# Expert stages of a four-layer gated network computed on rows sorted by expert, with results stored from ScalarE's queue

## The edit

Only the two chosen experts are computed for each row. Each of the three stages now has four steps, and each starts when the one before is done for all rows:

1. Routing. Per tile of 128 rows: normalize, turn, logits, two best, and the place of each row in its expert's region of a DRAM tensor `expert_rows` (ranks by a product with a triangular matrix). GpSimd scatters each normalized row to its two places by indirect DMA, 32 of them in a stage. One `rank` needs the running counts of the tile before.
2. A table of 39 sorted tiles (32 full ones and up to 7 more, since each expert's last tile is part full) with the expert and first row of each.
3. 39 sorted tiles: SyncE loads 128 rows, TensorE turns them, multiplies them with the weights of that tile's expert (chosen by a register), turns the hidden values and multiplies again. ScalarE copies the result out and stores it over the same rows of `expert_rows`, from its own queue.
4. GpSimd gathers each row's two results by indirect DMA (32 again) and VectorE adds them to `x` with their shares.

At the start of the program ScalarE's queue fills `expert_rows` with zeros: 19 transfers of 1 MB, 19.9 MB in all (19,456 rows of 1 KB). The weights' layout in SBUF changes to match.

```diff
+        SLOT_CAP = BATCH * SEQ
+        SLOT_TILES = 2 * BATCH * SEQ // P + EXPERTS - 1
+        FILL = 2048
+        FILL_ROWS = P * FILL // DIM
+        SLOT_ROWS = -(-((EXPERTS - 1) * SLOT_CAP + SLOT_TILES * P) // FILL_ROWS) * FILL_ROWS
+        expert_rows = nc.dram_tensor("expert_rows", (SLOT_ROWS, DIM), F32).ap()
+        fills = SLOT_ROWS // FILL_ROWS
+        zero_fill = ctx.enter_context(nc.semaphore("zero_fill"))
+        route_consts = ctx.enter_context(nc.semaphore("route_consts"))
+        earlier = sb("earlier", [P, P])
+        slots = sb("slots", [P, TILES, 2], U32)
+        shares = sb("shares", [P, 2, TILES])
+        def fill_rows(queue):
+
+            rows = expert_rows.rearrange("(p n) d -> p (n d)", p=P)
+            for c in range(fills):
+                queue.dma_start(rows[:, c * FILL:(c + 1) * FILL], attn_w[:, 8192:8192 + FILL]).then_inc(zero_fill, 16)
...
-                    def gate_up(g, u):
-                        off, rows = units[u]
-                        if not (first(g) and u < 2):
-                            pe.wait_ge(sem(hid2), at(hid2, g, u - 1))
-                        for a, b in enumerate((banks_g[u % 2], banks_u[u % 2])):
-                            for k in range(KC):
-                                mm = pe.matmul(b[0:rows, :], wgu[k][:, off + a * rows:off + (a + 1) * rows],
-                                               xT_g[:, k, :], start=(k == 0), stop=(k == KC - 1))
-                        mm.then_inc(sem(gu), 1)
...
+                    sp.wait_ge(zero_fill, 16 * fills)
                     load_next(sp, key)
+                    sp.wait_ge(sem(sc_s), since(sc_s, 32 * TILES))
+                    sp.wait_ge(sem(table_s), since(table_s, 9))
+                    for j in range(NT):
+                        if j >= 4:
+                            sp.wait_ge(sem(in_turned), since(in_turned, j - 3))
+                        row = sp.value_load(row_i[0:1, j:j + 1], min_val=0, max_val=SLOT_ROWS - P)
+                        sp.dma_start(x_in[:, j % 4, :], expert_rows[bass.ds(row, P), :]).then_inc(sem(x_loaded[j % 4]), 16)
...
+                    def rank(i):
+                        pe.wait_ge(sem(pm_s), at(pm_s, i, 1))
+                        if i == 0:
+                            pe.wait_ge(sem(acc_zero), since(acc_zero, 1))
+                        else:
+                            pe.wait_ge(sem(acc_s), at(acc_s, i, 0))
+                        if i >= 2:
+                            pe.wait_ge(sem(prod_s), at(prod_s, i, -1))
+                        pe.matmul(bank_s[i % 2][:, 0:EXPERTS], earlier[:, :], pm_r[:, i, :], start=True, stop=False)
+                        pe.matmul(bank_s[i % 2][:, 0:EXPERTS], ones[:, :], acc_r[:, i, :], start=False, stop=True)\
+                            .then_inc(sem(rank_s), 1)
+
+                    for i in range(-3, TILES):
+                        if 0 <= i + 2 < TILES:
+                            logits(i + 2)
+                        if 0 <= i:
+                            rank(i)
+                        if i + 3 < TILES:
+                            turn(i + 3)
...
+                    def gate_up(j):
+                        pe.wait_ge(sem(inT_s), since(inT_s, j + 1))
+                        if j >= 2:
+                            pe.wait_ge(sem(hid_s), since(hid_s, j - 1))
+                        for k in range(KC):
+                            mm = pe.matmul(bank_p[j % 2][:, 0:2 * hid], x_inT[:, j % 2, k, :],
+                                           ffn_w[:, bass.ds(experts[j] * (2 * hid) + k * EXPERTS * 2 * hid, 2 * hid)],
+                                           start=(k == 0), stop=(k == KC - 1))
+                        mm.then_inc(sem(gu_s), 1)
+
+                    def turn_hidden(j):
+                        pe.wait_ge(sem(hid_s), since(hid_s, j + 1))
+                        if j >= 2:
+                            pe.wait_ge(sem(hidT_s), since(hidT_s, j - 1))
+                        for c in range(n_down):
+                            mm = pe.transpose(bank_s[j % 2][0:rows_down, c * P:(c + 1) * P],
+                                              hid_b[:, j % 2, c * rows_down:(c + 1) * rows_down], ident[:, :])
+                        mm.then_inc(sem(hid_turned), 1)
+
+                    def down(j):
+                        pe.wait_ge(sem(hidT_s), since(hidT_s, j + 1))
+                        if j >= 2:
+                            pe.wait_ge(sem(y_s), since(y_s, j - 1))
+                        e = experts.pop(j)
+                        for c in range(n_down):
+                            mm = pe.matmul(banks_y[j % 2][:, 0:DIM], hidT_b[0:rows_down, j % 2, c, :],
+                                           ffn_w[0:rows_down, bass.ds(e * DIM + (wd_at + c * EXPERTS * DIM), DIM)],
+                                           start=(c == 0), stop=(c == n_down - 1))
+                        mm.then_inc(sem(down_s), 1)
...
+                    for j in range(NT + 2):
+                        if j + 1 < NT:
+                            turn_in(j + 1)
+                        if j < NT:
+                            gate_up(j)
+                        if j + 1 < NT:
+                            experts[j + 1] = pe.value_load(expert_i[0:1, j + 1:j + 2], min_val=0, max_val=EXPERTS - 1)
+                        if 1 <= j <= NT:
+                            turn_hidden(j - 1)
+                        if j >= 2:
+                            down(j - 2)
...
+                    def copy_y(j):
+                        act.wait_ge(sem(down_s), since(down_s, j + 1))
+                        if j >= 4:
+                            act.wait_ge(sem(y_stored[j % 4]), since(y_stored[j % 4], 16 * (j // 4)))
+                        act.activation(y_out[:, j % 4, :], banks_y[j % 2][:, 0:DIM], ACT.Copy).then_inc(sem(y_s), 1)
+                        row = act.value_load(row_i[0:1, j:j + 1], min_val=0, max_val=SLOT_ROWS - P)
+                        act.wait_ge(sem(y_s), since(y_s, j + 1))
+                        act.dma_start(expert_rows[bass.ds(row, P), :], y_out[:, j % 4, :]).then_inc(sem(y_stored[j % 4]), 16)
...
+                    def inverse_spread(i):
+                        pool.wait_ge(sem(aggr), at(aggr, i, 1))
+                        pool.tensor_tensor(var_r[:, i:i + 1], mv_r[:, i, 1:2], ln_eps[:, :], ALU.add).then_inc(sem(var), 1)
+                        pool.wait_ge(sem(var), at(var, i, 1))
+                        pool.tensor_tensor(rstd_r[:, i:i + 1], var_r[:, i:i + 1], minus_half[:, 0:1], ALU.pow)\
+                            .then_inc(sem(rstd), 1)
...
+                    def count_picks(i):
+                        pool.wait_ge(sem(pk_s), at(pk_s, i, 1))
+                        pool.tensor_tensor(pm_r[:, i, :], pick_r[:, i, 0, :], pick_r[:, i, 1, :], ALU.add).then_inc(sem(pm_s), 1)
+                        pool.wait_ge(sem(pm_s), at(pm_s, i, 1))
+                        if i == 0:
+                            pool.wait_ge(sem(acc_zero), since(acc_zero, 1))
+                        else:
+                            pool.wait_ge(sem(acc_s), at(acc_s, i, 0))
+                        pool.tensor_tensor(acc_r[:, i + 1, :], acc_r[:, i, :], pm_r[:, i, :], ALU.add).then_inc(sem(acc_s), 1)
+
+                    def scatter(i):
+                        pool.wait_ge(sem(slot_s), at(slot_s, i, 1))
+                        for n in range(2):
+                            pool.indirect_dma_start(
+                                out=expert_rows, out_offset=bass.IndirectOffsetOnAxis(ap=slots[:, i, n:n + 1], axis=0),
+                                in_=xn_r[:, i, :], in_offset=None).then_inc(sem(sc_s), 16)
+
+                    pool.wait_ge(zero_fill, 16 * fills)
+                    for i in range(-3, TILES + 1):
+                        if i + 3 < TILES:
+                            inverse_spread(i + 3)
+                        if 0 <= i + 1 < TILES:
+                            best_as_float(i + 1)
+                        if 0 <= i < TILES:
+                            count_picks(i)
+                        if 1 <= i:
+                            scatter(i - 1)
+
+                    def gather(i):
+                        if i >= 4:
+                            pool.wait_ge(sem(both_in), since(both_in, i - 3))
+                        for n in range(2):
+                            pool.indirect_dma_start(
+                                out=y_pair[:, i % 4, n, :], out_offset=None, in_=expert_rows,
+                                in_offset=bass.IndirectOffsetOnAxis(ap=slots[:, i, n:n + 1], axis=0))\
+                                .then_inc(sem(y_back[i % 4]), 16)
+
+                    pool.wait_ge(sem(hidT_s), since(hidT_s, NT))
+                    for b in range(4):
+                        pool.wait_ge(sem(y_stored[b]), since(y_stored[b], 16 * len(range(b, NT, 4))))
+                    for i in range(TILES):
+                        gather(i)
...
+                    for i in range(-3, TILES + 1):
```

(148 more changed lines are left out.)

213 lines of the change are left out of this document (127 added, 86 removed).

## The computation

```python
# x: (2048, 256), one expert stage; layers 0 to 2
n = layernorm(x)                               # 2048 x 256
logits = n @ w_gate                            # 2048 x 8
top, idx = top_k(logits, 2)                    # two experts of eight for each row
w = softmax(top)
for e in range(8):
    h = silu(n @ Wg[e]) * (n @ Wu[e])          # 2048 x F
    y_e = h @ Wd[e]                            # 2048 x 256
out = sum over the two chosen experts of w * y_e   # the other six have weight zero
x = x + tanh(g_ffn[layer]) * out
```

## Where the time went without the edit

| | |
|---|---|
| median of two runs | 2505.53 us |
| profiled execution, its span | 2498.1 us |
| TensorE matmul busy | 2232.7 us, 89% |
| TensorE weight load busy | 1455.8 us, 58% |
| VectorE busy | 1478.3 us, 59% |
| ScalarE busy | 620.1 us, 25% |
| GpSimd busy | 473.3 us, 19% |
| moved by DMA | 41.52 MB, 17 GB/s on average |

### Its profile

How to read it: one execution, slowest core, us unless ns; L and a number is a source line. 1 busy time by engine, 2 the same in 40 slices (tenths; PEclk the granted TensorE clock), 3 DMA queues, 4 the chain that set the end, 5 groups by cost and what they waited for, 6 DMA issues and landing times. The chain is left out here.

```text
span 2498.1 us, 36181 instructions
## 1 busy us (share of the span) xinstructions
PE 2232.7 (89%) x12183; PEld 1455.8 (58%) x12183; DVE 1478.3 (59%) x3144; ACT 620.1 (25%) x1206; POOL 473.3 (19%) x570
## 2 busy tenths in 40 slices
PE   4888799979999999899999687788999999999986
PEld 2555456546666666544444354445656568999975
DVE  3888756556666666444443689884544445555554
ACT  1333311133333333210110243431111112222211
POOL 3666300023333333100000243340000000000000
PEclk9888799989999999999999789888999999999996
DMA  4000020030000000000000300002000000000001
GB/s 112 5 3 4 27 76 0 0 75 7 6 6 6 6 6 5 18 1 0 0 0 0 106 4 3 4 2 87 0 1 0 0 1 14 9 9 9 9 5 34
DMA packets 65524, 41.52 MB, mean 17 GB/s; under 512 B 21035, under 2 KB 64181, under 8 KB 64693
## 3 DMA queue, kind: packets, MB, share of 16 engines
q1 hardware_dynamic: 62960, 40.31, 5.6%
q10 hardware_dynamic: 2500, 0.40, 0.2%
HBM read 38.60 MB, written 2.10 MB: 16 GB/s over the span
## 5 line engine op out<-in xcount | busy, mean ns | idle before, releaser
L428 PE MATMUL bank_p<-qk_all,ffn_w 128*128 128x512 f32 (+1 forms) x576 | 267.6, 609 | 0.0
L428 PE MATMUL bank_s<-qk_all,ffn_w 128*128 128x512 f32 (+1 forms) x576 | 259.0, 592 | 0.0
L1391 PE MATMUL bank_s<-qk_all,o_all 128*64 128x512 f32 x384 | 148.0, 910 | 61.1 <-DVE E L1641 38.6
L428 PEld LDWEIGHTS bank_p<-qk_all,ffn_w 128*128 128x128 f32 (+1 forms) x576 | 109.8, 193 | 126.5 <-issue 125.1
L439 PE MATMUL bank_o<-ffn_w,E 128*128 128x256 f32 (+2 forms) x640 | 176.0, 400 | 1.3 <-DVE x L533 1.3
L439 PE MATMUL bank_y<-ffn_w,E 128*128 128x256 f32 (+2 forms) x640 | 175.9, 400 | 0.0
L428 PEld LDWEIGHTS bank_s<-qk_all,ffn_w 128*128 128x128 f32 (+1 forms) x576 | 107.9, 187 | 114.9 <-issue 111.9
L493 DVE SCALAR_TENSOR_TENSOR PT<-PT,bank_p 128x512 f32<-128x512 f32 (+1 forms) x72 | 49.5, 687 | 203.4 <-ACT PT L472 203.4
L439 PEld LDWEIGHTS bank_o<-ffn_w,E 128*128 128x128 f32 (+2 forms) x640 | 110.7, 189 | 90.5 <-issue 80.8
L335 POOL TENSOR_TENSOR o_all<-o_all,ln_eps 128x4 f32<-128x4 f32 x16 | 3.2, 199 | 729.9 <-DVE o_all L329 729.9
L439 PEld LDWEIGHTS bank_y<-ffn_w,E 128*128 128x128 f32 (+2 forms) x640 | 111.1, 189 | 52.1 <-issue 42.4
(11 more groups left out here) (273 smaller groups left out, 4153.6 us busy)
## 6 DMA issues: line engine op xcount, KB each, us to landing
c_tok<-in_ctx_dram SPq DMA_DIRECT2D x64, 64.0 KB, 1.8
attn_w<-in_L_xattn_Wq_dram SPq DMA_DIRECT2D x2, 2048.0 KB, 8.0
attn_w<-in_L_xattn_Wo_dram SPq DMA_DIRECT2D x2, 2048.0 KB, 15.4
ffn_w<-in_L_ffn_wi_dram SPq DMA_DIRECT2D x4, 512.0 KB, 6.2
c_even<-in_ctx_dram SPq DMA_DIRECT2D x32, 64.0 KB, 2.3
c_odd<-in_ctx_dram SPq DMA_DIRECT2D x32, 64.0 KB, 2.3
ffn_w<-in_L_ffn_Wg_dram SPq DMA_DIRECT2D x4, 512.0 KB, 6.5
ffn_w<-in_L_ffn_Wu_dram SPq DMA_DIRECT2D x4, 512.0 KB, 7.3
```

The source lines that it names most:

```text
L428: mm = pe.matmul(b[0:rows, :], wgu[k][:, off + a * rows:off + (a + 1) * rows], xT_g[:, k, :], start=(k == 0), stop=(k == KC - 1))
L1391: mm = pe.matmul(bank_s[g % 2][rows, :], qkT_n[:, f, rows], kb[:, f, b, h0:h0 + 8, :], start=True, stop=True)
```

## Timing with the edit

Run time went down by 6.9%.

The changed kernel takes 2330.66 us (median of two runs, 2325.88 and 2335.45) against 2505.53 us. The ratio is 0.9307, with a 95% interval of 0.9278 to 0.9336, so it is faster by about 175 us. The prediction was 2500 us with a range of 2390 to 2620 us.

The account below looks back on a forecast made before the run. The prediction took TensorE to bound all three old expert stages. From 2505 us it took 54 us saved in the stages, added 40 for the zero fill and 9 for a lower clock: 2500 us, range 2390 to 2620 us.

Parts of the forecast that it names:

- what bounds: All three old expert stages: TensorE sets their time, busy 182 of 189 us, 342 of 349 and 346 of 352.
- the first stage loses: First expert stage: it becomes longer by 66 us, from 189 to 255 us.
- the cost of a sorted tile: Expert stages' tile loops: 2.7, 3.3 and 3.9 us a tile, so 39 tiles cost 105, 129 and 152 us.
- A turn (transpose) of 128 x 128: TensorE in each sorted tile: 0.24 us a transpose, 0.5 us to turn the input.
- the length of routing: Start of each expert stage: 19 rounds at about 5 us, 95 us, wholly on the path.
- An indirect transfer: GpSimd's scatters and gathers: assumed to take 1.2 us each, with no row showing one.
- table and landings: Each expert stage, added to the routing rounds: 12 us.
- The gather: End of each expert stage: 32 gathers and the last additions take 43 us, wholly on the path.
- the fill: Zero fill during the first attention stage: 19.9 MB at some 350 GB/s hold ScalarE for about 40 us.
- The lower clock behind idle stretches: TensorE after the idle routing and gathering: a lower clock takes about 9 us more.
- The named risk: An indirect transfer holds GpSimd for 2 us, not 1.2; 192 of them add about 150 us, giving 2650 us.

## Review

### Why the prediction was wrong

The prediction put every expert stage too long. Two prices failed: a sorted tile (71 us too much in all), for which a row at half clock was taken, and the routing (88 us too much), for which every round got the price of a full one and the table was added although it runs beside the scatters.

**Main cause of the measured time.** Each expert stage before computed 128 products of a 128-row tile with an expert; now it computes 39. The three stages took 889.6 us, of which TensorE was busy 870.2. The sorted tiles take 315.3 us, and the new routing and gather, in which TensorE computes no expert product, take 362 us. The stages together are 212 us shorter. Against that stand 31 us of later start and 7 us behind the gathers, which leaves the measured 174 us of the span. With 19 of the 39 tiles left out the kernel took 2191.34 us, 139 us less, and routing and gather kept their length: the tile step is a count times 1.8, 2.5 and 3.1 us, and 9 to 10 us a stage for filling and draining.

**Right: what bounds, and which terms exist.** The prediction said that TensorE bounds the old stages, that routing and gather lie wholly on the path, that the first stage loses and that the zero fill delays the first attention stage. All showed. The first stage lost 12 us: its old product cost only 1.48 us (189 / 128), and each of the 39 left costs 2.05 (80 / 39). So the products went from 189 to 80 us, 109 less, and 121 us of routing and gather ate that. The stage was expected to lose 66 us.

**Wrong: the cost of a sorted tile.** It was put at 2.7, 3.3 and 3.9 us, 386 us in all; measured are 80.0, 106.5 and 128.8 us, 315 us. Most of the 71 us is one misread row. A turn (transpose) of 128 x 128 was taken as 0.24 us from eight of them at 310.39 us in the kernel before. The window around that row shows a granted clock of half speed:

```profile
310.00:312.40 2.40, 1.94 (x8) 1.57 (x8) 1.21 (x4) 0.03 (x1) 0.00 (x0) 0.50 0.99 420
```

In the tile loop, at full clock, a turn takes 0.11 us. At three or four turns a tile that is 15 to 20 us a stage, about 56 us in all. A further 37 us were allowed for register reads and waits (about 0.6, 0.15 and 0.2 us a tile beyond the prediction's own products and turns), which run beside the products: in eight tiles of the third stage TensorE was busy 24.15 of 24.15 us. Against both stand 28 us that were put at nothing, the filling and draining of the three loops. The last 6 us are not accounted for singly.

**Wrong: the length of routing.** Routing with the table and the landings was put at 95 + 12 = 107 us a stage, and measured 78 us; that is 88 us over three stages. An indirect transfer was assumed at 1.2 us and measures 1.25 us from one to the next (mostly 0.95 to 1.03 us busy), so the assumption was close; no row stood behind it, so that was luck. Here are the third stage's scatters in the kernel after (shortest, median and longest in ns, first and last start in us), then the last one and the operation of VectorE that ends the table:

```profile
L647 POOL DMA_INDIRECT expert_rows<-qk_all,slots x32: 969/986/1093, 1638.5 to 1701.6; - x32
```
```profile
1701.62 0.97 POOL L647 DMA_INDIRECT expert_rows<-qk_all,slots  x1 [0.30 <-issue]
1701.81 0.20 DVE L749 SCALAR_TENSOR_TENSOR mask_add<-tile_ids,mask_add 128x39 int32<-128x39 f32 x1
```

Routing starts at 1627.3 us. So 11.2 us pass before the first scatter, 64 us with the 32 scatters, and 2.2 us until the first sorted rows are loaded at 1704.8 us. The first two parts make 75 us where 19 rounds of 5 us were charged: the first three rounds, without scatters, take 2.0 to 2.1 us each and the full ones 4.55 us. The third part is 2.2 us where 12 were charged for table and landings, since VectorE ends the table (1702.0 us) while the last scatter still runs. The scatters lie in the path of a round: with one of the two left out it fell to 3.30 us, a stage's routing to about 58.7 us, and the kernel to 2268.30 us. The gather was put at 43 us and measured 43 us, on the same assumed 1.2 us.

**Nearly right: the fill and the clock.** The fill was put at 40 us and measured 31 us. The mechanism was as said, ScalarE held in its issues, but the size came from two figures that miss on both sides. The prediction took 350 GB/s, 57 us for all bytes, less the 17 us of some 6 MB still waiting when ScalarE is free. Measured were 405 GB/s while ScalarE issued (17.5 to 43.2 us), so about 10.4 of the 19.9 MB had moved and 9.5 MB were still waiting. ScalarE was held for 25.7 us, and the first attention stage started 25.5 us later, at 43.6 in place of 18.1 us. With nine of the issues moved into the attention stage, bytes unchanged, the stage started 14.8 us earlier, the first expert stage 14.2 us earlier, and the kernel took 2314.77 us. A region of half the size gave nearly the same, 2317.68 us.

The other 5.5 us are the traffic that still runs beside the first attention stage, which the prediction left out: the stage takes 294.1 us where it took 288.6. With nine of the 19 transfers issued by GpSimd (2347.88 us in all) the stage began only when the traffic had stopped, at 67.7 us, and then it took 289.1 us. With 12.6 MB in place of 19.9 it took 291.5. The first context tile shows it. TensorE gets it 7.3 us after the stage's start, with 4.4 us of waiting for its load, and in the kernel before after 2.7 us:

```profile
18.12 3.48 SPq L598 DMA_DIRECT2D c_tok<-in_ctx_dram  x2
...
20.81 0.42 PE L212 MATMUL bank_t<-ident,c_tok 128*128 128x128 f32 x1
```

The lower clock behind idle stretches was put at 9 us, without a working. The attention stages behind a gather are longer by 4.9 and 2.2 us, 7 in all; what the clock costs at the start of the tile loops is part of the 28 us above.

**The named risk.** An indirect transfer of 2 us did not occur. All four errors had the same sign, 71 + 88 + 9 + 2 = 170 us, and together they are the miss of 169 us. The range reached 110 us below the sum, which was too little for four prices that were all too high.

**The second half of the change.** Storing from ScalarE's queue matters only in the first stage. With the stores on SyncE's queue again the kernel took 2347.06 us; the first stage's tiles rose from 80.0 to 98.3 us, the others stayed within 1.5 us. A load and a store with their register reads take SyncE 2.21 us, more than the 1.8 us of a tile of F = 128 and less than 2.5 and 3.0 us. What sets the 1.8 us itself was not tested. In the first stage's loop TensorE shows busy for 59.5 of 60 us (424 to 484 us), but a tile there takes it 1.62 us at best (450.69 to 452.31 us) and the next one 2.04 us. ScalarE's own round of copies, tanh, register read and issue takes 1.63 us at best (430.86 to 432.49 us), so the two are about equal.

### What to carry to other kernels

When dense work is replaced by a sorted or sparse form, price the form by two numbers, a rate per remaining product and a fixed cost per stage that does not shrink. Here the fixed cost was 121 us (routing and gather), so a stage of 189 us lost and stages of 350 us won by more than 100.

Before a duration is taken from a row, read the granted clock of its own window: here the same transpose took 0.24 us at a clock of 0.50 and 0.11 us at 1.00.

A queue is an engine too. Count its cycle (register read, address, issue; 1.1 us here), not the issue alone (0.33 to 0.36 us), and remember that a long row of large issues holds its engine and whatever waits for that engine.

### What the runs showed of the hardware

- A 128-row indirect transfer of 1 KB rows holds GpSimd for 0.95 us (gather) or 0.97 to 1.03 us (scatter) in most cases. The next gather starts 1.25 us after one, the second scatter of a pair 1.29 to 1.34 us after the first.
- ScalarE's queue took 19 transfers of 1 MB only over 25.7 us, and 10.9 us for ten of them in the run with the fill in two parts. The traffic was 417 to 419 GB/s from 20 to 60 us. The Trainium skill, page "DMA: Bandwidth & Descriptors", section "Specifications", gives a ceiling of 435 GB/s on the SBUF side; the trace stays below it and so agrees.
- A register read from SBUF (TENSOR_LOAD) took 0.27 us on SyncE, 0.28 us on ScalarE and 0.30 us on TensorE's queue, medians. The Trainium skill, page "DMA: Bandwidth & Descriptors", section "Latency and other measured facts", gives a floor of about 0.6 us for `tensor_load`. The measurement decides: it is half of that or less here.
- A block in which GpSimd had issued plain transfers ended only as their traffic stopped (67.7 us), where the same bytes issued by ScalarE alone let the next block start at 43.6 us. Whether the hardware or the code at a block's end asks for that was not tested. It is one run.
- The granted clock was 0.50 to 0.52 over the three routing steps, although TensorE was busy 41 of 78 us in them, and 0.50 over the gathers, in which it was idle. The first pair of turns of the third stage's tiles took 0.69 us, at 1706.68 us, where the clock from 1704.8 to 1710 us was 0.50, and a later pair 0.38 us, at 1754.59 us, where it was 1.00.
